# A depthwise convolution between two engines: half of its taps summed in PSUM, the other half and the gate moved to GpSimd

## The chip, the core and the metric

One core of a Trainium2 chip runs the whole network in one launch. The metric is the device time of that launch in microseconds (us), the median of three runs. TensorE (PE) multiplies matrices into PSUM; VectorE (DVE), ScalarE (ACT) and GpSimd (POOL) work element by element; SyncE (SP) only issues DMAs here. PSUM has eight banks of 512 fp32 columns.

## The reference, cut to what matters

Four residual blocks follow each other on 16 images of 192 channels and 56x56 pixels. The change lies in the second, the spectral block:

```python
x = x + _L1_conv_ref(_gn(x), ...)

def _L1_conv_ref(x, fft_filter, w_in, w_dw, w_out):
    t = jnp.einsum('bchw,oc->bohw', x, w_in)
    tp = t.reshape(b, hid, hb, P, wb, P)
    tf = jnp.fft.rfft2(tp, axes=(3, 5))
    tf = tf * fft_filter[None, :, None, :, None, :]
    tp = jnp.fft.irfft2(tf, s=(P, P), axes=(3, 5))
    t = tp.reshape(b, hid, h, w)
    t = jax.lax.conv_general_dilated(t, w_dw, window_strides=(1, 1), padding='SAME', feature_group_count=hid, ...)
    x1, x2 = (t[:, :hid // 2], t[:, hid // 2:])
    g = jax.nn.gelu(x1, approximate=False) * x2
    return jnp.einsum('bchw,oc->bohw', g, w_out)
```

`_gn` normalises over groups of six channels. The block that follows starts with a `_gn` of this block's result, so it needs a scale and a shift per image and channel.

## The kernel before

`build` runs six stages one after the other, each a block of its own: taps prepared, convolution l0, `spectral_block` (l1), `scan_block` (l2), a small stage and convolution l3. Between two stages all engines meet.

`spectral_block` works image by image (16), with the 192 channels as two halves of 96 partitions. `turns` calls `stage(g, p, done, left)` on each engine. In stage g the engines do the depthwise part of image g, the filter of image g + 1, and the gate, projection and statistics of image g - 1; `p` is the buffer of image g. A stage goes through NS + BEHIND = 19 slots (`s` or `k`). The filter cuts an image into 28 pairs of 8x8 patches, in 16 batches of two pairs (every fourth of one):

- PE `filter_image` (L920 on): in slot s the input projection T(s) (L931), the transform Z(s - 1) (L938) and the inverse Y(s - 3) (L949). `project` (L951) in slots 4 to 17 is the output projection O of 14 chunks of 448 pixels.
- ACT `keep` copies T(s) to SBUF (L1009) and Y(s - 3) into a padded image `ypad` (L1018). `normalise` (L1001), in slots 5, 9, 13 and 17, prepares image g + 2.
- DVE `scale_z` multiplies Z by the filter's gain (L1083).

T, Z, Y and O have two PSUM banks each, so each writer may be one batch ahead of its reader.

The depthwise 3x3 convolution is nine taps for each half of the channels. For the first half (h = 0) ACT makes the first tap of each half image (`first_tap`, L1023) and DVE adds the other eight in place in SBUF (`tap`, L1088, 1568 elements each, 16 instructions). For the second half ACT makes the first tap too, then `product` (L1028) writes one tap's product into one of two buffers `prod`, and POOL adds it to `acc` (L912), 14 times; two of its taps are DVE's (`tap_second`, also L1088). Then ACT's `gelu` (L1033) and DVE's `gate` (L1115) form g, PE projects, DVE adds the `residual` (L1123) and takes `statistics` (L1128, L1134).

The scale for the next block is made for image g - 2 within stage g by the class `Norm`: two small matmuls (L115, L128) in a corner of an O bank, eleven operations on 96x2 by DVE (L121 to L154, L1142, L1143), and a square root by ACT. SP stores it (`store_scale`).

The order on each engine is written out by hand: lists of slots (GELU, GATE, TAP0, POOL_AT, VECTOR_AT), within a slot the order of the lines in `stage`. SP's queue in a stage is: load of image g + 2, scale of image g - 2, store of image g - 1 in two halves, reload of image g for the residual in two halves.

Of the kernel before, what the change touches and what calls it, by code (L numbers as in the profile page):

```python
# [27 lines left out]
PX = H * W  # L28
# [717 lines left out]
def spectral_block(nc, spare, io, mid, const):  # L746
# [14 lines left out]
    VECTOR = [(0, t) for t in range(1, 2)] + [(1, t) for t in range(8, 9)]  # L761
    VECTOR_AT = (5, 14)
    NP, NV = len(POOL), len(VECTOR)
    MEAN, VAR, ROOT, SCALE = 5, 9, 11, 12
    NCH, CW = 7, PX // 7
    with ExitStack() as ctx:
# [27 lines left out]
        mv = sb("mv", [HC, NHALF, 2])  # L794
        nscale = sb("nscale", [HC, NHALF, 2])
# [12 lines left out]
        tap0, taps = [sem("tap0_0"), sem("tap0_1")], sem("taps_0")  # L808
        products, taps_pool, taps_dve = sem("tap_products"), sem("taps_1_pool"), sem("taps_1_dve")
        gelu_done, gated = sem("gelu"), sem("gated")  # L810
        o_done, added = sem("o_psum"), sem("residual_added")
        st_done = sem("stats6")
        scale_done, scale_stored = sem("next_scale"), sem("next_scale_stored")
        stored = [sem("stored0"), sem("stored1")]
        chain = Chain(sem("scale_chain"), 1)

        norm = Norm(nc, ctx, "l1_next", NHALF, g6[:], O[(MEAN - PROJECT) % 2][:, CW:CW + NHALF], GN_EPS)
# [4 lines left out]
        gn2b = mid["gn2"].rearrange("(h c) b v -> b c h v", h=NHALF)  # L822
# [13 lines left out]
        def seen(h, p, part, t):  # L836

            y, x = part * rows + t // 3, t % 3
            return image(h, p)[:, y:y + rows, x:x + W]

        @block.sync
        def _(sp):
# [27 lines left out]
            def store_scale(g):  # L870
                sp.wait_ge(scale_done, g + 1)
                met()
                sp.dma_start(of(gn2b, g), nscale[:]).then_inc(scale_stored, 16)

            def stage(g, p, done, left):
                if left >= 2:
                    load(g + 2)
                if done >= 2:
                    store_scale(g - 2)
                if done:  # L880
                    store(g - 1)
                load_res(g)

            sp.sem_inc(scale_stored, 16)
# [3 lines left out]
            store_scale(B - 2)  # L888
            store(B - 1)
            store_scale(B - 1)  # L890
            for o in range(NHALF):
                sp.wait_ge(stored[o], 16 * B)
            sp.wait_ge(scale_stored, 16 * B + 16)

        @block.gpsimd
        def _(pool):
# [4 lines left out]

            def stage(g, p, done, left):
                for q, (part, t) in enumerate(POOL):
                    if q == 0:
                        pool.wait_ge(tap0[1], PARTS * g + 1)
                    if q == NP // 2:
                        pool.wait_ge(taps_dve, NV * g + NV // 2)
                    if q not in (0, NP // 2):
                        pool.wait_ge(taps_pool, NP * g + q + 2)
# [4 lines left out]
            turns(pool, B, stage)  # L914

        @block.tensor
        def _(pe):
            mm = nc.tensor.matmul

            def filter_image(g, s):  # L920
# [12 lines left out]
                if 1 <= s <= NS:  # L933
# [3 lines left out]
                    wait(pe, z_kept, k - 1)  # L937
                    mm(Z[(s - 1) % 2][:, 0:n * C], dft[:], tc[:, (s - 1) % 2, 0:n * C], start=True, stop=True).then_inc(z_done, 1)  # L938
# [13 lines left out]
            def project(g, p, k):  # L952
# [4 lines left out]
                pe.wait_ge(added, 2 * NCH * g + k + 1)  # L957
                mm(O[k % 2][0:HC, 0:CW], w_out[:, o * HC:(o + 1) * HC], acc[:, p, 0, ch * CW:(ch + 1) * CW], start=True, stop=True).then_inc(o_done, 1)  # L958

            def stage(g, p, done, left):  # L960
                for s in range(NS + BEHIND):
# [4 lines left out]
                    if done >= 2 and s == MEAN:  # L966
                        norm.pe_mean(pe, g - 2, mv[:, :, 0])
                    if done >= 2 and s == VAR:
                        norm.pe_var(pe, g - 2)
# [7 lines left out]
            for g in (B - 2, B - 1):  # L977
                norm.pe_mean(pe, g, mv[:, :, 0], [(added, 2 * NCH * (g + 1) + 2)])
                norm.pe_var(pe, g)
                if g == B - 2:  # L980
                    for k in range(2 * NCH):
                        project(B - 1, 1, k)

        @block.scalar
        def _(act):
# [35 lines left out]
            def first_tap(g, p, h, part):  # L1021
                act.wait_ge(y_kept, NS * (g + 1))
                a_(acc_part(p, h, part), seen(h, p, part, 0), ACT.Copy, scale=w_dw[:, h, 0:1]).then_inc(tap0[h], 1)  # L1023
# [6 lines left out]
            def gelu(g, p, part):  # L1030
                act.wait_ge(taps, 8 * PARTS * (g + 1) - (PARTS - 1 - part))
# [3 lines left out]
            def stage(g, p, done, left):  # L1035
                for s in range(NS + BEHIND):
                    if s == BEHIND and left and done:
                        act.wait_ge(taps, 8 * PARTS * g)
                        act.wait_ge(taps_dve, NV * g)
# [3 lines left out]
                    if s == 0:  # L1043
                        first_tap(g, p, 0, 1)
                    if s in GELU and done:
                        gelu(g - 1, 1 - p, GELU.index(s))
                    if s in TAP0:
                        first_tap(g, p, 1, PARTS - 1 - TAP0.index(s))
                    if s in POOL_AT:
                        product(g, p, POOL_AT.index(s))  # L1050
                    if s == ROOT and done >= 2:
                        norm.act_root(act, g - 2)
                    if left >= 2 and s % (NS // PA) == 1 and s > 1:
                        normalise(g + 2, s // (NS // PA) - 1, True)
                if left:
                    if done:
                        act.wait_ge(o_done, 2 * NCH * g)
                    first_tap(g + 1, 1 - p, 0, 0)
# [7 lines left out]
            first_tap(0, 0, 0, 0)  # L1066
            turns(act, B, stage)
            norm.act_root(act, B - 2)
            for part in range(PARTS):
                gelu(B - 1, 1, part)  # L1070
            norm.act_root(act, B - 1)

        @block.vector
        def _(dve):
            v = nc.vector

            def scale_z(g, s):
# [5 lines left out]
                v.tensor_tensor(zc[:, s % 4, 0:n * C].rearrange("p (j o) -> p j o", o=C), Z[s % 2][:, 0:n * C].rearrange("p (j o) -> p j o", o=C),  # L1083
                                gain[:].unsqueeze(1).to_broadcast([128, n, C]), ALU.mult).then_inc(z_kept, 1)

            def accumulate(p, h, part, t):
                a = acc_part(p, h, part)
# [969 lines left out]
```

## Time and profile before

| | us |
|---|---|
| median of 3 runs | 9638.13 (9637.76 to 9644.46) |
| the profiled execution | 9643.01 |
| its span | 9641.3 |
| granted TensorE clock, mean | 0.936 |

In what follows an engine's busy time is the time in which one of its instructions ran; the brackets at the end of a row are the idle time before it and what ended it. Where instructions of an engine overlap a little, the sum of a group's durations is larger than the time the engine was busy. An image takes one turn of the loop, so what repeats once per image is divided by the images in the stretch.

### The profile page before, as it was taken

How to read it: one execution, taken by the hardware profiler on the slowest of the kernel's cores; microseconds unless marked ns; L12 is line 12 of the kernel's file. 1: busy time of each engine (PE TensorE's matmuls, PEld its weight loads, DVE VectorE, ACT ScalarE, POOL GpSimd, SP SyncE). 2: the span in 40 equal slices, each digit the busy share in tenths (PEclk: the TensorE clock that was granted, in tenths of full speed). 3: DMA queues.
4: the chain of work that ended last, by engine and by line, in shares of the span. 5: the costliest groups of instructions: out<-in, count | busy, mean ns of one | idle time of the engine just before them, and what ended most of it. 6: DMA issues, size and time to landing. Idle time of an engine off the chain costs nothing. (4 is left out here: it accounts for less than half of the span.)

```text
span 9641.3 us, 129403 instructions
## 1 busy us (share of the span) xinstructions
PE 8120.7 (84%) x37557; PEld 5007.7 (52%) x37557; DVE 7311.6 (76%) x7682; ACT 4784.2 (50%) x10492; POOL 4743.6 (49%) x1965
## 2 busy tenths in 40 slices
PE   7999999997666665588888888888888888799999
PEld 4666666665544454244444444444444444466666
DVE  3555555554999999799999999999999999833333
ACT  1222222223555555466666666666666666544444
POOL 0000000000757566587888888888888888600000
PEclk9999999998888887799999999999999999999999
DMA  5666666563232322222222222222322223244444
GB/s 138 152 148 152 149 144 158 141 159 96 49 90 60 90 60 70 81 76 83 75 82 76 81 76 81 76 81 75 83 77 80 78 79 82 66 125 123 125 122 114
DMA packets 333327, 952.73 MB, mean 99 GB/s; under 512 B 69201, under 2 KB 201201, under 8 KB 310897
## 3 DMA queue, kind: packets, MB, share of 16 engines
q1 hardware_dynamic: 310576, 789.77, 31.8%
q0 software_dynamic: 11264, 77.21, 3.4%
q10 hardware_dynamic: 10752, 77.10, 2.4%
q8 instruction: 322, 5.28, 0.2%
q14 instruction: 413, 3.38, 0.1%
HBM read 778.67 MB, written 165.21 MB: 98 GB/s over the span
## 5 line engine op out<-in xcount | busy, mean ns | idle before, releaser
L1671 POOL TENSOR_TENSOR l_hc<-l_h,l_crep 128x1176 f32<-128x1176 f32 x1024 | 2533.9, 2478 | 795.7 <-DVE l_h L1710 480.4
L433 PE MATMUL l_psum_conv<-l_hi,l_toep 112*128 112x432 f16 (+8 forms) x9600 | 2586.1, 332 | 10.4 <-issue 8.0
L1479 PE MATMUL l_psum_y<-l_hc,l_ident 128*128 128x392 f32 x6168 | 2278.1, 514 | 86.0 <-DVE l_y L1721 83.7
L1479 PEld LDWEIGHTS l_psum_y<-l_hc,l_ident 128*128 128x128 f32 x6168 | 1214.3, 200 | 974.7 <-issue 124.6
L433 PE MATMUL l_psum_conv<-l_lo,l_toep 112*128 112x416 f16 (+5 forms) x4800 | 1591.1, 331 | 0.0
L1710 DVE TENSOR_TENSOR_SCAN l_h<-l_decay,l_psum_dub 128x1179 f32<-128x1179 f32 x576 | 1502.8, 2609 | 53.5
L1575 ACT ACTIVATE l_decay<-l_delta,l_aneg 128x392 f32<-128x392 f32 x2313 | 1310.0, 610 | 1.2 <-POOL l_delta L1627 0.5
L912 POOL TENSOR_TENSOR l_acc<-l_acc,l_prod 96x1568 f32<-96x1568 f32 x224 | 1010.0, 4511 | 549.2 <-ACT l_prod L1028 534.0
L433 PEld LDWEIGHTS l_psum_conv<-l_hi,l_toep 112*128 112x128 f16 x9600 | 947.3, 99 | 612.1 <-issue 17.4
L1694 DVE TENSOR_TENSOR l_psum_dub<-l_du,l_psum_b 128x1179 f32<-128x1179 f32 x768 | 1067.1, 1389 | 72.3 <-ACT l_du L1562 39.2
L389 POOL DMA_DIRECT2D l_x<-in_x x32 | 16.5, 516 | 1982.9 <-DVEq L648 1928.3
L525 ACT ACTIVATE l_y<-l_psum_out 96x224 f32<-96x224 f32 x1792 | 533.1, 349 | 708.1 <-PE l_psum_out L457 637.5
L1088 DVE SCALAR_TENSOR_TENSOR l_acc<-l_ypad,l_w_dw,l_acc 96x1568 f32<-96x1568 f32 x288 | 873.1, 3041 | 0.0
L508 ACT ACTIVATE l_conv<-l_psum_conv 128x448 f32<-128x448 f32 x768 | 416.8, 543 | 837.7 <-PE l_psum_conv L433 837.5
L1472 PE MATMUL l_psum_b<-l_bcs,l_sel 128*128 128x393 bf16 x769 | 264.3, 344 | 614.5 <-DVE l_psum_dub L1694 608.7
L1705 DVE TENSOR_TENSOR_SCAN l_h<-l_psum_dub,l_state,l_dub_pool 128x392 f32<-128x392 f32 x672 | 648.1, 1014 | 81.0 <-ACT l_psum_dub L1580 80.5
L1654 POOL TENSOR_TENSOR l_dub_pool<-l_du,l_brep 128x1176 f32<-128x1176 f32 x256 | 633.3, 2474 | 0.0
L958 PE MATMUL l_psum_o<-l_acc,l_w_out 96*96 96x448 f32 x448 | 266.6, 686 | 421.4 <-DVE l_xres L1123 387.7
L615 DVE TENSOR_TENSOR l_lo<-l_psum_in,l_hi 112x384 f16<-112x384 f32 x448 | 247.1, 557 | 482.5 <-ACT l_hi L515 473.5
L433 PEld LDWEIGHTS l_psum_conv<-l_lo,l_toep 112*128 112x128 f16 x4800 | 470.8, 98 | 263.2 <-issue 2.5
L655 DVE SCALAR_TENSOR_TENSOR l_out<-l_y,l_coef,l_x 96x3136 f32<-96x3136 f32 x32 | 111.4, 3481 | 642.4 <-ACT l_y L525 642.4
L457 PE MATMUL l_psum_out<-l_ident,l_conv 128*96 128x128 f32 x3584 | 544.8, 275 | 31.2 <-ACT l_y L525 30.4
(235 smaller groups left out, 12283.7 us busy)
## 6 DMA issues: line engine op xcount, KB each, us to landing
l_toep<-taps_l SPq DMA_DIRECT2D x384, 645.8 KB
l_crep<-bc_seq SPq DMA_DIRECT2D x1028, 196.0 KB, 3.4
l_toep<-taps_l SPq DMA_DIRECT2D x384, 173.2 KB
l_brep<-bc_seq SPq DMA_DIRECT2D x514, 98.0 KB, 3.2
l_x<-x SPq DMA_DIRECT2D x132, 294.0 KB, 4.6
x<-l_xo SPq DMA_DIRECT2D x130, 294.0 KB, 3.5
l_x<-in_x POOLq DMA_DIRECT2D x32, 1176.0 KB, 8.3
x<-l_out ACTq DMA_DIRECT2D x32, 1176.0 KB, 8.7
```

The source lines that it names most:

```text
L433: last = mm(CV[j][:, i0 * B:(i0 + n) * B], rows_[:, r * PITCH:r * PITCH + OUT], img[:, p, i0 + d:i0 + d + n, c * B:(c + 1) * B], start=(d ...
L457: last = nc.tensor.transpose(BT[k % 2][0:GP, i * OUT:(i + 1) * OUT], conv[j][:, p, b * per + i, :], ident[:])
L525: last = nc.scalar.activation(y[k // nb][:, (k % nb) * BW:(k % nb + 1) * BW].rearrange("p (i r x) -> p i r x", r=2, x=W)[:, :, r, :], rows ...
L912: nc.gpsimd.tensor_tensor(a, a, prod[:, q % 2, :].rearrange("c (y x) -> c y x", x=W), ALU.add).then_inc(taps_pool, 1)
L1088: return v.scalar_tensor_tensor(a, seen(h, p, part, t), w_dw[:, h, t:t + 1], a, ALU.mult, ALU.add)
L1479: last = mm(Yb[k][:, 0:TS], ident[:], hc[:, n % RING, k, :], start=(n == 0), stop=(n == NST - 1))
L1575: a_(decay[:, m % 4, k, 1:TE], delta[:, j % 2, k, :], ACT.Exp, scale=aneg[:, k, n:n + 1]).then_inc(decay_done, 1)
L1654: nc.gpsimd.tensor_tensor(dubp[:], du[:, j % 2, :, 1:TE], brep[:, p % 2, :].unsqueeze(1).to_broadcast([128, ND, TS]), ALU.mult).then_inc(d ...
L1671: nc.gpsimd.tensor_tensor(hc[:, n % RING], h[:, n % 4, :, 1:TE], crep[:, q % CRING, n % CN, :].unsqueeze(1).to_broadcast([128, ND, TS]), A ...
L1694: v.tensor_tensor(row.rearrange("p (k x) -> p k x", k=ND) if fused(n) else Db[:, :, 0:TE], du[:, j % 2], Bb[:, 0:TE].unsqueeze(1).to_broad ...
L1705: v.tensor_tensor_scan(h[:, n % 4, k, 1:TE], Db[:, k, 0:TS], dubp[:, k, :], start, ALU.mult, ALU.add).then_inc(h_done, 1)
L1710: v.tensor_tensor_scan(h[:, n % 4].rearrange("p k x -> p (k x)"), decay[:, nth(n) % 4].rearrange("p k x -> p (k x)"), row, 0.0, ALU.mult, ...
```

## The change

- The first half's taps are no longer summed in SBUF. The image is cut into seven units of 8 rows (448 pixels). Two banks `A` in PSUM hold the running sums of two units: DVE writes the first tap there (`tensor_scalar`), adds seven in place, and the ninth goes to `acc` in SBUF. That is 63 instructions per image; 4 per slot in slots 0 to 3, then three or four.
- All taps of the second half but the first are POOL's (16 adds, products in slots 1 to 16), and so is the gate, as two multiplications behind the first and the second add of the next image. GELU stays in slots 0 and 1; the first taps of the second half move to slots 0 and 3.
- The banks for this come from Z and O, which have one each now: Z(s) waits for the scaling of Z(s - 1), O for the residual before it.
- The scale of the next block is not made per image. Mean and variance of each image are stored to DRAM (`mv2`); behind the last image all are loaded into one tile and one pass makes the 16 scales, which are stored at once.

The parts that the prediction speaks of (the rest are the same changes at the other ends of the waits):

```diff
-    GELU, GATE = (0, 1), (2, 3)
+    GELU, GATE = (0, 1), (1, 2)
-    TAP0 = (2, 3)
-    POOL = [(1, t) for t in range(1, 8)] + [(0, t) for t in range(2, 9)]
-    POOL_AT = tuple(range(3, 17))
+    TAP0 = (0, 3)
+    POOL = [(1, t) for t in range(1, 9)] + [(0, t) for t in range(1, 9)]
+    POOL_AT = tuple(range(1, 17))
+    UNITS = 7
+    ROWS = H // UNITS
+    VECTOR = [(u, t) for first in range(0, UNITS, 2) for t in range(9) for u in range(first, min(first + 2, UNITS))]
+    EARLY, PER = 4, 4
...
-        Z = [bank("psum_z0"), bank("psum_z1")]
+        Z = bank("psum_z")
-        O = [bank("psum_o0"), bank("psum_o1")]
+        O = bank("psum_o")
+        A = [bank("psum_a0"), bank("psum_a1")]
...
+            def gate(g, p, part):
+                pool.wait_ge(gelu_done, PARTS * g + part + 1)
+                pool.wait_ge(taps_pool, NP * (g + 1) + 2 if part == 0 else NP * (g + 1) - NP // 2 + 2)
+                x = slice(part * PX // PARTS, (part + 1) * PX // PARTS)
+                nc.gpsimd.tensor_tensor(acc[:, p, 0, x], acc[:, p, 0, x], acc[:, p, 1, x], ALU.mult).then_inc(gated, 1)
...
+                    if q in GATE and done:
+                        gate(g - 1, 1 - p, GATE.index(q))
...
-                    wait(pe, z_kept, k - 1)
+                    wait(pe, z_kept, k)
...
-                pe.wait_ge(added, 2 * NCH * g + k + 1)
+                pe.wait_ge(added, 2 * NCH * g + k + 2)
...
             def tap(g, p, m):
+                u, t = VECTOR[m]
+                y = A[u % 2][0:HC, 0:CW].rearrange("c (y x) -> c y x", x=W)
+                before = [q for q in range(m) if VECTOR[q][0] % 2 == u % 2]
+                wait(dve, taps, NV * g + (before[-1] + 1 if before else 0))
                 if t == 0:
+                    v.tensor_scalar(y, unit(0, p, u, t), w_dw[:, 0, t:t + 1], None, ALU.mult).then_inc(taps, 1)
                 else:
+                    to = y if t < 8 else acc[:, p, 0, u * CW:(u + 1) * CW].rearrange("c (y x) -> c y x", x=W)
+                    v.scalar_tensor_tensor(to, unit(0, p, u, t), w_dw[:, 0, t:t + 1], y, ALU.mult, ALU.add).then_inc(taps, 1)
...
+            sp.wait_ge(mv_moved, 16 * B + 32)
+            sp.dma_start(every[:].rearrange("c (h b) v -> c h b v", h=NHALF), mid["mv2"].rearrange("(h c) b v -> c h b v", h=NHALF)).then_inc(mv_moved, 16)
+            sp.wait_ge(scale_done, 2)
+            sp.dma_start(mid["gn2"].rearrange("(h c) b v -> c h b v", h=NHALF), nscale[:].rearrange("c (h b) v -> c h b v", h=NHALF)).then_inc(scale_stored, 16)
```

## Rows read from the trace of the kernel before

**Rows 1.** Busy time by windows: stretch, length, five engines, granted clock, DMA share, GB/s.
```profile
2668.56:3150.72 482.16, 310.92 (x1440) 237.32 (x1440) 460.72 (x391) 276.58 (x398) 314.46 (x70) 0.82 0.29 75
...
3953.60:8420.00 4466.40, 3728.44 (x10843) 2028.61 (x10843) 4207.63 (x3389) 2736.36 (x6107) 3599.92 (x1541) 0.95 0.28 78
```

**Rows 2.** Timeline of VectorE, the ends of three images (start, us, instruction, idle before).
```profile
2668.02 0.54 DVE L1134 BATCH_NORM_AGGREGATE l_mv<-l_st 96x2 f32<-96x42 f32 x2 [0.16 <-DVE l_st L1128]
...
3150.18 0.54 DVE L1134 BATCH_NORM_AGGREGATE l_mv<-l_st 96x2 f32<-96x42 f32 x2 [0.16 <-DVE l_st L1128]
...
3947.34 0.54 DVE L1134 BATCH_NORM_AGGREGATE l_mv<-l_st 96x2 f32<-96x42 f32 x2 [0.16 <-DVE l_st L1128]
```

**Rows 3.** Groups of VectorE in the same stretch (count, busy us, mean ns, idle).
```profile
L1088 DVE SCALAR_TENSOR_TENSOR l_acc<-l_ypad,l_w_dw,l_acc 96x1568 f32<-96x1568 f32 x90 | 261.8, 2917 | 0.0
L1128 DVE BATCH_NORM_STATS2 l_st<-l_xres 96x6 f32<-96x448 f32 x70 | 42.5, 612 | 0.0
L1123 DVE TENSOR_TENSOR l_xres<-l_xres,l_psum_o 96x448 f32<-96x448 f32 x70 | 42.2, 604 | 0.0
L1083 DVE TENSOR_TENSOR l_z<-l_psum_z,l_gain 128x384 f32<-128x384 f32 x80 | 39.1, 489 | 18.6 <-issue 13.8 <-PE l_psum_z L938 4.7
L1115 DVE TENSOR_TENSOR l_acc<-l_acc 96x1568 f32<-96x1568 f32 x10 | 34.4, 3439 | 0.0
L153 DVE TENSOR_SCALAR l_next_t<-l_next_t 96x2 f32<-96x2 f32 x5 | 16.8, 3351 | 0.2
...
L134 DVE TENSOR_SCALAR l_next_ve<-l_psum_o 96x2 f32<-96x2 f32 x5 | 0.7, 142 | 0.0
```

**Rows 4.** Timeline of all engines around an add of POOL.
```profile
2987.93 0.62 DVE L1123 TENSOR_TENSOR l_xres<-l_xres,l_psum_o 96x448 f32<-96x448 f32 x1
2988.16 3.50 POOL L912 TENSOR_TENSOR l_acc<-l_acc,l_prod 96x1568 f32<-96x1568 f32 x1 [2.93 <-ACT l_prod L1028]
2988.47 4.84 DVE L1088 SCALAR_TENSOR_TENSOR l_acc<-l_ypad,l_w_dw,l_acc 96x1568 f32<-96x1568 f32 x1
```

**Rows 5.** One line each, whole span: count, duration ns min/median/max, first and last start.
```profile
L912 POOL TENSOR_TENSOR l_acc<-l_acc,l_prod x224: 3479/4860/5100, 2408.5 to 3900.4; 96x1568 f32<-96x1568 f32 x112
...
L1123 DVE TENSOR_TENSOR l_xres<-l_xres,l_psum_o x224: 593/603/618, 2498.7 to 3945.9; 96x448 f32<-96x448 f32 x112
...
L1727 DVE SCALAR_TENSOR_TENSOR l_xo<-l_psum_p,l_vec,l_x x195: 597/601/627, 4058.8 to 8407.9; 128x392 f32<-128x392 f32 x195
...
L1671 POOL TENSOR_TENSOR l_hc<-l_h,l_crep x1024: 2387/2484/2580, 4013.3 to 8389.9; 128x1176 f32<-128x1176 f32 x171
```

**Rows 6.** Timeline of ScalarE: start of image 0, and a seam of two images.
```profile
2397.58 1.60 ACT L1023 ACTIVATE l_acc<-l_ypad,l_w_dw 96x1568 f32<-96x1568 f32 x1
...
3047.90 1.41 ACT L1001 ACTIVATE l_xn<-l_xin,l_gn 96x448 f32<-96x448 f32 x2
...
3053.10 0.47 ACT L1009 ACTIVATE l_t<-l_psum_t 128x384 f32<-128x384 f32 x1
...
3056.38 1.51 ACT L1033 ACTIVATE l_acc<-l_acc 96x1568 f32<-96x1568 f32 x1
...
3065.19 1.60 ACT L1028 ACTIVATE l_prod<-l_ypad,l_w_dw 96x1568 f32<-96x1568 f32 x1
```

**Rows 7.** Timeline of TensorE, a batch of two without a stop.
```profile
3066.83 1.46 PE L931 MATMUL l_psum_t<-l_w_in,l_xn 96*128 96x192 f32 x8
3068.13 0.81 PE L938 MATMUL l_psum_z<-l_t,l_dft 128*128 128x384 f32 x2
```

**Rows 8.** Timeline of TensorE, last image's projections.
```profile
3938.34 0.99 PE L958 MATMUL l_psum_o<-l_acc,l_w_out 96*96 96x448 f32 x2 [0.19 <-DVE l_xres L1123]
```

**Rows 9.** Timeline of SP's queue and of ScalarE's first normalise; start of the next stage.
```profile
3055.75 0.33 SPq L868 DMA_DIRECT2D x<-l_xres  x1
...
3083.45 2.16 ACT L1001 ACTIVATE l_xn<-l_xin,l_gn 96x896 f32<-96x896 f32 x2 [10.54 <-DMA l_gn<-gn]
...
3953.57 0.36 SPq L1338 DMA_DIRECT2D l_ident<-c_ident  x1
```

More of the change, by code:

```diff
@@ L839, in seen, with unit, taps_in @@
             return image(h, p)[:, y:y + rows, x:x + W]
+        def unit(h, p, u, t):
+            y, x = u * ROWS + t // 3, t % 3
+            return image(h, p)[:, y:y + ROWS, x:x + W]
+        def taps_in(k):
+            if k < EARLY:
+                return VECTOR[k * PER:(k + 1) * PER]
+            rest, slots = NV - EARLY * PER, NS + BEHIND - EARLY
+            return VECTOR[EARLY * PER + (k - EARLY) * rest // slots:EARLY * PER + (k - EARLY + 1) * rest // slots]
         @block.sync
@@ L914, in _ @@
             turns(pool, B, stage)
+            for part in range(PARTS):
+                gate(B - 1, 1, part)
         @block.tensor
@@ L936, in filter_image @@
                     pe.wait_ge(t_kept, k + 1)
[L937 to L938 removed]
+                    wait(pe, z_kept, k)
+                    mm(Z[:, 0:n * C], dft[:], tc[:, (s - 1) % 2, 0:n * C], start=True, stop=True).then_inc(z_done, 1)
                 if s >= BEHIND:
@@ L976, in _ @@
             turns(pe, B, stage)
[L977 to L982, printed above, removed]
+            for k in range(2 * NCH):
+                project(B - 1, 1, k)
+            pe.wait_ge(mv_moved, 16 * B + 48)
+            pe.wait_ge(t_kept, NS * B)
+            pe.sem_inc(norm.stats, 1)
+            norm.pe_mean(pe, 0, every[:, :, 0])
+            norm.pe_var(pe, 0)
         @block.scalar
@@ L1022, in first_tap @@
                 act.wait_ge(y_kept, NS * (g + 1))
-                a_(acc_part(p, h, part), seen(h, p, part, 0), ACT.Copy, scale=w_dw[:, h, 0:1]).then_inc(tap0[h], 1)
+                wait(act, gated, PARTS * (g - 1))
+                a_(acc_part(p, h, part), seen(h, p, part, 0), ACT.Copy, scale=w_dw[:, h, 0:1]).then_inc(tap0, 1)
             def product(g, p, q):
@@ L1030, in gelu @@
             def gelu(g, p, part):
-                act.wait_ge(taps, 8 * PARTS * (g + 1) - (PARTS - 1 - part))
+                act.wait_ge(taps, NV * g + PART_TAPS[part])
                 a = acc[:, p, 0, part * PX // PARTS:(part + 1) * PX // PARTS]
@@ L1173, in _ @@
             turns(dve, B, stage)
-            for g in (B - 2, B - 1):
-                norm.dve_spread(dve, g, mv[:, :, 0], mv[:, :, 1])
-                norm.dve_eps(dve, g)
-                next_scale(g)
-                if g == B - 2:
-                    for part in range(PARTS):
-                        gate(B - 1, 1, part)
-                    for k in range(2 * NCH):
-                        residual(B - 1, k)
-                        statistics(B - 1, k)
-                    image_statistics(B - 1)
+            for k in range(2 * NCH):
+                residual(B - 1, k)
+                statistics(B - 1, k)
+            image_statistics(B - 1, 1)
+            norm.dve_spread(dve, 0, every[:, :, 0], every[:, :, 1])
+            norm.dve_eps(dve, 0)
+            norm.dve_rstd(dve, 0)
+            v.tensor_copy(nscale[:, :, 0], norm.r[:]).then_inc(scale_done, 1)
+            v.scalar_tensor_tensor(nscale[:, :, 1], norm.mg[:], -1.0, norm.r[:], ALU.mult, ALU.mult).then_inc(scale_done, 1)
 PAIRS = B // 2
```

132 lines of the change are left out of this document (39 added, 93 removed).

## The prediction

> **What bounds the kernel now.** The change touches one of six stages, so I first asked what that stage costs and who sets its pace. The stage table by windows gives it [rows 1]: over 482.16 us of the spectral stage VectorE is busy 460.72, TensorE 310.92, POOL 314.46, ScalarE 276.58. The stretch holds five images, because the row that closes an image (the two aggregates of its statistics) stands at 2668.02 and again five images later at 3150.18 [rows 2]: 96.4 us an image, of which VectorE works 92. TensorE's granted clock is 0.82 there against 0.95 in the scan stage [rows 1], so part of the time it runs at the lower of its two levels, 1.2 instead of 2.4 GHz: it stops again and again to wait.
>
> The list of VectorE's groups over the same stretch says where its time goes [rows 3]: 90 taps of 1568 elements (18 an image) at 2917 ns, ten gates at 3439 ns, and tiny operations on 96x2 that take microseconds. Why they are so long is seen in the timeline [rows 4]. A GpSimd add starts at 2988.16 and runs 3.50 us; the tap issued 0.3 us later lasts 4.84 us, the length of the rest of the add and of its own work. The adds suffer in turn: 3479 ns at the shortest, 4860 in the median [rows 5]. So taps and adds take turns. Not every VectorE operation does: the residual add (image part and one PSUM operand, 448 elements) stays between 593 and 618 ns in all 224 executions [rows 5], though POOL is busy 65% of the stage. What VectorE pays is thus not arithmetic but the turn-taking of operations that work on SBUF alone: with two inputs as the taps, or with one, as the 96x2 scalar operation (3351 ns mean; the like operation that reads PSUM 142 [rows 3]).
>
> **VectorE's part of the change.** Removed per image: 18 taps (261.8/5 = 52.4 us), two gates (34.4/5 = 6.9), the per-image scale chain (its dearest row is 16.8/5 = 3.4). Kept: statistics 42.5, residual 42.2 and the scaling of Z 39.1, each over 5, with the aggregates 25.4 us together [rows 3]. Added: 63 taps of 448 elements, which read the image from SBUF and the sum from PSUM. No row has an operation whose PSUM input is also its output. The nearest rows: the residual add, 603 ns for the same 448 elements, and a scalar_tensor_tensor with one PSUM operand in the scan stage, 601 ns for 392, which scaled by length is 687 [rows 5]. I take 0.64, between the two, because the operation is the second's and the length the first's. The next operation starts 0.08 us before the end of one (residual at 2987.93 for 0.62, tap at 2988.47 [rows 4]), so a tap takes 0.56; with a little for its wait I count 0.58. That wait is for the tap two before, on the same bank, which has ended by then; only the seventh unit has no partner and waits 0.1 nine times. Sum: 63 x 0.58 + 25.4 = 62 us; with 0.687 and no overlap, 69.
>
> Here a rule speaks against the change. The Trainium skill, "VectorE: DVE Perf Modes", section on the TRN2 errata, charges VectorE a fixed latency per instruction, more for a PSUM source (120 cycles) than for SBUF (58), and advises tiles of at least 512 elements; the change makes 63 operations of 18. By that page an estimate per tap is (120 + 448)/0.96 = 592 ns, or 63 x 0.592 = 37.3 us: VectorE 62.7 by the rule, 62 by the rows. Either is less than the 52.4 us of the taps that go.
>
> **POOL's part.** It gets 16 adds and two gates instead of 14 adds, each 1568 elements from SBUF to SBUF. Undisturbed, an add takes 3.50 [rows 4] (shortest 3479 ns [rows 5]); with VectorE's taps out of its way I take that, plus 0.15 for the wait on its own predecessor: 3.65. Bounds: 5.10, the longest, and 3.31, the scan stage's 2484 ns for 1176 elements scaled by length [rows 5]. Eighteen make 65.7 us: POOL becomes the busiest engine.
>
> **Who feeds POOL at the seam of two images.** Products go through two buffers, so product 15 can start when add 13 ends; call this moment zero. POOL then has two adds, 7.3 us. ScalarE must do, in its order: product 15 (1.6), last normalise (1.4), two keeps of Y (of fewer columns than a keep of T; 0.8 I count), keep T (0.5), first tap (1.6), GELU (1.5), keep T, GELU, product 0: 11.0 us [rows 6]. So the period is 11.0 + 16 x 3.65 = 69.4 us, if nobody else is late. The removed square root and its table loads are on ScalarE, which has time left; I count nothing for them.
>
> **TensorE beside it.** With one bank for Z and one for O, TensorE and VectorE wait for each other in a ring: Z (0.81), its scaling (0.49 [rows 3]), residual (0.60), O (0.8, its 0.99 less the overlap), T (1.3, its start to Z's) and two semaphore steps of 0.2 [rows 7, 8] make 4.4 us a batch of two patches, about 3.2 for a single one, at full clock. Between the keeps of T 4 (18.4 after zero, behind product 2, which waits for add 0) and of T 15 (63.7, behind product 13, 5.7 before the next zero) POOL's pace leaves 45.3 us. Eight of the first and three of the second lie there: 44.8. At full clock it just fits. The clock now is 0.82; TensorE will stop less, so I take 0.88, half way to the scan stage's 0.95: the ring's 2.9 us of matmuls become 3.3, eight rings of 4.8 and three of 3.4 make 48.6, 3.3 late. Period 69.4 + 3.3 = **73 us**. With 0.82 it would be 75.
>
> **The SP queue.** Per image one store of means and variances (as small as the scale's store that it replaces) is moved ahead of the image stores, and its wait is met long before; the old one waited for the scale chain. The load of the image after next still follows the residual's reload: last store at 3055.75, image there at 3083.45 (it ends ScalarE's idle 10.54 us) [rows 9]: 27.7 us. By the order of VectorE's slots the last residual comes about 1.6 us after moment zero, so the image is there at 29.3; ScalarE wants it behind product 4, which follows add 2 (two gates and add 0 and 1 before it: 11.0 + 5 x 3.65 = 29.3) and 1.6 us of its own, at 30.9. It is 1.6 us early. I count nothing, but the cover is thin.
>
> **The ends.** Padded image 0 is complete at 2397.6 [rows 6]; keep, first tap, keep, product: first add at 2401.7 instead of 2408.5 [rows 5]. Fourteen adds to the first moment zero, 2452.8; 11.0 to the next image's first add, 2463.8; 14 periods of 73, 3485.8; then 16 adds and four gates, 73: 3558.8. The last image's 14 projections run with a single O bank: 0.99 + 0.2 + 0.6 + 0.2 = 2.0 us each at full clock [rows 8], more at first; three start before the last gate ends, so some 29 after it; statistics 1.3; then, new on the path, a store of means and variances and a reload of all, which no row shows; the old tail from the last aggregate's end (3947.88 [rows 2]) to the next stage's first DMA (3953.57 [rows 9]) is 5.7 and holds the scale chain and one store, so I put 2 us on each (bounds nothing and 5.7); then that tail again, 5.7. Sum 40: the stage ends at 3599, where it ended at 3953.57.
>
> **Sum:** 354 us less. The profiled execution is 9643.01 us (span 9641.3), 4.9 above the median 9638.13; against the median 9284 us. One us of period is 14 us. A measurement of this kernel can tell about 0.2%, 19 us, from no change.
>
> **Rivals.**
> 1. *VectorE becomes the bound.* Either the seven first taps per image take turns with POOL as the 96x2 scalar operation does (3.35 against 0.14: 7 x 3.2 = 22 us), or reading and writing one bank costs a second cycle (49 in-place taps x 448/0.96 = 23 us). Both give 62 + 23 = 85, with the seam 86: 13 more x 14, 9466 us. For it: no row shows either. Against the first: a first tap has a PSUM side too, as the 142 ns operation has. The Trainium skill, "Advanced Engine Details and Errata", section VectorE Performance Modes, wants source and destination both in SBUF for the mode with two ports, which a first tap into PSUM is not; by that half of this rival falls away, and no run here shows it. 12%.
> 2. *The transfer becomes the bound.* If the last residual comes 7 us later than I order it (VectorE's taps stand between the last residuals), the image comes 5 us late, POOL starves once per image, period 78 to 82: 9354 to 9410. For it: ScalarE waits 10.54 us for this load already. 14%.
> 3. *Cheaper.* Adds at 3.31, full clock: 11.0 + 16 x 3.46 = 66.4 and 1.7 late, 68: 9208. For it: the scan stage's adds; against: the same tile's shortest is 3479. 10%.
> 4. *Slower.* The change does not do what it says: taps with a PSUM sum still take turns. Each of POOL's 18 operations lets one tap pass, 18 x 4.23 = 76, the other 45 taps 26, the rest 25: a period of 127, 54 more than 73, some 760 us: 10040 us. It decides from a period of 98.3 (73 + 354/14). Against: 593 to 618 ns of the residual add. 4%.
> The forecast, period 69 to 78, 9228 to 9354, has 60%.
>
> **Numbers.** The range takes in the forecast, the cheaper case and the transfer: 9195 to 9425; out are 1 and 4, 16%. Faster by over 0.2%: all but rival 4 and a sliver.
>
> **What would show it.** Right: taps near 0.6 us without spread, POOL's adds at 3.5 and busy about 90% of a period near 73, a gap of about 4 us before add 0, clock near 0.9, stage end near 3600. Wrong: first taps or in-place taps over 1 us; ScalarE idle on the load of gn before the normalise; TensorE waiting on residuals for over 1 us a batch; adds still at 4.5.

## The result, and the profile after

The changed kernel takes 9293.97 us (median of 4 runs, 9288.49 to 9295.24) against 9639.14 for the kernel before beside it: a ratio of 0.964, 95% interval 0.9623 to 0.9657. The next stage's first DMA now issues at 3601.58 instead of 3953.57 [rows 9]. The spectral stage thus ends 352 us earlier; the two spans differ by 349.1, so the other stages together are 3 us longer.

Busy time by windows, five images of the changed kernel, with the columns of [rows 1]:

```profile
2607.88:2972.99 365.11, 287.88 (x1420) 219.26 (x1420) 304.27 (x545) 259.62 (x381) 315.86 (x90) 0.91 0.39 99
```

An image takes 73.0 us here instead of 96.4. VectorE works 60.9 of them (92 before), POOL 63.2; the granted clock is 0.91 instead of 0.82. VectorE's timeline shows the ends of images 0 and 12, which answer to [rows 2]:

```profile
2533.19 0.54 DVE L1133 BATCH_NORM_AGGREGATE l_mv<-l_st 96x2 f32<-96x42 f32 x2 [0.17 <-DVE l_st L1126]
...
3410.77 0.54 DVE L1133 BATCH_NORM_AGGREGATE l_mv<-l_st 96x2 f32<-96x42 f32 x2 [0.23 <-DVE l_st L1126]
```

Twelve periods in 877.58 us: 73.1 each. The lines of the taps, of POOL's adds and of its gates, over the whole span (count, duration ns min/median/max, first and last start; [rows 5]):

```profile
L1113 DVE SCALAR_TENSOR_TENSOR l_psum_a<-l_ypad,l_w_dw,l_psum_a x784: 666/678/686, 2400.4 to 3534.7; 96x448 f32<-96x448 f32 x196
L1113 DVE SCALAR_TENSOR_TENSOR l_acc<-l_ypad,l_w_dw,l_psum_a x112: 666/670/677, 2410.4 to 3535.5; 96x448 f32<-96x448 f32 x112
...
L1110 DVE TENSOR_SCALAR l_psum_a<-l_ypad,l_w_dw x112: 614/677/682, 2399.2 to 3528.4; 96x448 f32<-96x448 f32 x112
...
L938 POOL TENSOR_TENSOR l_acc<-l_acc,l_prod x256: 3484/3520/3538, 2400.9 to 3544.3; 96x1568 f32<-96x1568 f32 x128
...
L926 POOL TENSOR_TENSOR l_acc<-l_acc x32: 3479/3522/3542, 2466.1 to 3551.4; 96x1568 f32<-96x1568 f32 x32
```

Hardly any spread is left in them. An add was 4860 ns in the median [rows 5], a tap 2917 ns in the mean [rows 3]: the turn-taking is gone.

The seam of two images (product 15 of one to the first add of the next), timeline of ScalarE, then of POOL:

```profile
2885.96 1.59 ACT L1054 ACTIVATE l_prod<-l_ypad,l_w_dw 96x1568 f32<-96x1568 f32 x1
2888.40 0.45 ACT L1043 ACTIVATE l_ypad<-l_psum_y 96x128 f32<-96x128 f32 x2 [0.85 <-PE l_psum_y L977]
2888.74 1.40 ACT L1026 ACTIVATE l_xn<-l_xin,l_gn 96x448 f32<-96x448 f32 x2
2890.80 0.34 ACT L1043 ACTIVATE l_ypad<-l_psum_y 96x64 f32<-96x64 f32 x2 [0.66 <-PE l_psum_y L977]
2892.18 0.49 ACT L1034 ACTIVATE l_t<-l_psum_t 128x384 f32<-128x384 f32 x1 [1.04 <-PE l_psum_t L959]
...
2897.58 1.51 ACT L1059 ACTIVATE l_acc<-l_acc 96x1568 f32<-96x1568 f32 x1 [1.65 <-DVE l_acc L1113]
2899.00 1.59 ACT L1054 ACTIVATE l_prod<-l_ypad,l_w_dw 96x1568 f32<-96x1568 f32 x1
...
2918.13 1.60 ACT L1054 ACTIVATE l_prod<-l_ypad,l_w_dw 96x1568 f32<-96x1568 f32 x1 [4.39 <-POOL l_acc L938]
2920.09 2.16 ACT L1026 ACTIVATE l_xn<-l_xin,l_gn 96x896 f32<-96x896 f32 x2 [0.35 <-DMA l_gn<-gn]
```

```profile
2900.66 3.51 POOL L938 TENSOR_TENSOR l_acc<-l_acc,l_prod 96x1568 f32<-96x1568 f32 x1 [7.83 <-ACT l_prod L1054]
```

From product 15 (2885.96) to the next image's first add (2900.66) 14.7 us pass. Four waits that the forecast's chain did not hold add up to 4.2: two for Y, one for T, and 1.65 for the last tap ahead of the second GELU. Further on two things arrive together: ScalarE's product 4 waits 4.39 us for POOL, and behind it the first normalise waits 0.35 us for the image. SyncE's queue, same seam:

```profile
2892.47 0.33 SPq L884 DMA_DIRECT2D x<-l_xres  x1
2893.23 5.96 SPq L878 DMA_DIRECT2D l_xres<-x  x2
2899.52 0.33 SPq L870 DMA_DIRECT2D l_xin<-x  x1
```

Store, then the two reloads, then the image's load, which is thus issued 7.1 us behind the store. The middle of the image, timeline of TensorE:

```profile
2938.80 0.99 PE L986 MATMUL l_psum_o<-l_acc,l_w_out 96*96 96x448 f32 x2 [0.74 <-DVE l_xres L1121]
...
2942.26 0.99 PE L986 MATMUL l_psum_o<-l_acc,l_w_out 96*96 96x448 f32 x2 [0.30 <-DVE l_xres L1121]
```

Each projection O waits for the residual before it, as the single bank O demands. From slot 6 to slot 16 ScalarE's product moves from 2922.84 to 2960.10, 3.73 us a slot. POOL's adds in a row start 3.57 us apart (14 of them take 49.95 us in the last image, which has no filter beside it).

### The profile page after: what moved, and what is told of

Same layout as the page of the kernel before. It is cut to its first block and busy times, and to the rows that moved or that the text cites. A ratio compares the mean times of both kernels' runs of the same rounds, so it can differ in the third digit from the quotient of the medians.

```text
span 9292.2 us, 130377 instructions
## 1 busy us (share of the span) xinstructions
PE 8054.2 (87%) x37497; PEld 4948.0 (53%) x37497; DVE 6800.9 (73%) x8190; ACT 4734.5 (51%) x10442; POOL 4745.3 (51%) x2029
## 5 line engine op out<-in xcount | busy, mean ns | idle before, releaser
L938 POOL TENSOR_TENSOR l_acc<-l_acc,l_prod 96x1568 f32<-96x1568 f32 x256 | 900.0, 3518 | 198.5 <-ACT l_prod L1054 184.9
L1451 PEld LDWEIGHTS l_psum_b<-l_bcs,l_sel 128*128 128x128 bf16 x769 | 74.1, 96 | 948.5 <-DVE l_psum_dub L1673 923.1
L389 POOL DMA_DIRECT2D l_x<-x x32 | 19.1, 596 | 1025.8 <-DVEq L656 967.0
```

Source lines behind the costliest of these rows:

```text
L938: nc.gpsimd.tensor_tensor(a, a, prod[:, q % 2, :].rearrange("c (y x) -> c y x", x=W), ALU.add).then_inc(taps_pool, 1)
```

## The experiments

All ratios are to the kernel before, with 95% intervals; "period" is the mean of the first twelve distances between the aggregates, as above.

**e1: the change with its sums in SBUF.** The same units of 8 rows, but the running sum lies in `acc`.

```diff
-                y = A[u % 2][0:HC, 0:CW].rearrange("c (y x) -> c y x", x=W)
+                y = acc[:, p, 0, u * CW:(u + 1) * CW].rearrange("c (y x) -> c y x", x=W)
```

> The changed kernel with one edit: the same 63 taps of 448 elements keep their running sums in SBUF (in acc) instead of the two PSUM banks, so a tap has two SBUF inputs again. Theory (what the change removed is the turn-taking of VectorE and POOL): taps wait for POOL's adds again, one tap per POOL operation, a period of up to 127 us an image instead of 73, 9700 to 10050 us, taps over 1 us in the mean with a wide spread. Rival (the gain comes from the work that left VectorE and from the single scale pass; where the sum lies is incidental): taps stay near 0.68, 9280 to 9350 us.

Measured: 10002.25 us, ratio 1.0374 (1.0355 to 1.0392); period 117.9. The same lines in this kernel:

```profile
L1113 DVE SCALAR_TENSOR_TENSOR l_acc<-l_ypad,l_w_dw,l_acc x896: 662/675/3995, 2398.3 to 4252.7; 96x448 f32<-96x448 f32 x180
...
L1110 DVE TENSOR_SCALAR l_acc<-l_ypad,l_w_dw x112: 380/442/3776, 2397.6 to 4245.8; 96x448 f32<-96x448 f32 x112
```

Half of the taps are as fast as with PSUM (median 675 against 678 ns), but others last up to 3995, and over six images (2605.6 to 3310) the mean is 1461 ns against 679. POOL's timeline, then VectorE's, show three taps that take 7.44 us while two adds run, where three take 1.86 undisturbed:

```profile
2704.64 7.33 POOL L938 TENSOR_TENSOR l_acc<-l_acc,l_prod 96x1568 f32<-96x1568 f32 x2 [9.59 <-ACT l_prod L1054]
```

```profile
2705.61 7.44 DVE L1113 SCALAR_TENSOR_TENSOR l_acc<-l_ypad,l_w_dw,l_acc 96x448 f32<-96x448 f32 x3
```

So the cut into units, the gates on POOL and the single scale pass do not carry the change by themselves: without the sums in PSUM the kernel is slower than the one before.

**e2: the kernel before with the single scale pass alone** (means and variances stored per image, all 16 scales made at the end).

```diff
-                        norm.pe_mean(pe, g - 2, mv[:, :, 0])
...
+            norm.pe_mean(pe, 0, every[:, :, 0])
```

> The kernel before with the scale pass alone: means and variances stored per image, one pass over all images at the end; taps, gate and banks as before. Theory (VectorE is the bound, and the chain of tiny operations costs it some 12 us an image by waiting for POOL): a third to a half of the whole gain of 345 us, 9450 to 9550 us. Rival 1 (the taps then wait for POOL instead, as one operation passes per add whatever it is): under 60 us, 9580 to 9640. Rival 2 (the pass gives most of the gain): below 9400.

Measured: 9561.88 us, ratio 0.9917 (0.9902 to 0.9933); period 89.8 instead of 96.8 (the kernel before, same twelve distances). It is worth 80 us where the tiny operations take turns, between what the two views expected.

**e3: the taps earlier**, so that the last one is not late at the seam.

```diff
-    EARLY, PER = 4, 4
+    EARLY, PER = 8, 5
```

> The changed kernel with VectorE's taps moved earlier in a stage: 5 per slot in slots 0 to 7, the other 23 over slots 8 to 18. Theory (the seam of two images is longer than ScalarE's own 11 us because VectorE is late there: GELU waits for the last taps, O for the last residuals, Y and T behind it): 2 to 4 us an image less, 9230 to 9265 us, and POOL's gap before an image's first add shrinks from 7.8 towards 4. Rival (POOL's 18 operations set the period): no change, 9285 to 9300.

Measured: 9289.96 us, ratio 0.9635 (0.9621 to 0.9648); period 73.0. The wait for the tap is gone and nothing is gained. ScalarE's groups say where it went, here over twelve images, 2533.2 to 3410 us (count, busy us, mean ns, idle before), first the changed kernel, then e3:

```profile
L1026 ACT ACTIVATE l_xn<-l_xin,l_gn 96x896 f32<-96x896 f32 (+1 forms) x96 | 94.5, 1035 | 6.0 <-DMA l_gn<-gn 6.0
```

```profile
L1026 ACT ACTIVATE l_xn<-l_xin,l_gn 96x896 f32<-96x896 f32 (+1 forms) x96 | 94.4, 1032 | 10.8 <-DMA l_gn<-gn 10.8
```

The wait for the last tap was 19.8 us in these images and is 0.0 in e3. The wait for the image takes back 4.8 of it, so the transfer has no cover left; but the waits for T and Y grow as well, by 23.4 us together. The rival's time came true; its reason, that POOL's operations set the period, falls with e4.

**e4: two of the 16 adds cut to one row.**

```diff
-                    nc.gpsimd.tensor_tensor(a, a, prod[...], ALU.add).then_inc(taps_pool, 1)
+                    n = 1 if t == 8 else rows
+                    nc.gpsimd.tensor_tensor(a[:, 0:n], a[:, 0:n], prod[...][:, 0:n], ALU.add).then_inc(taps_pool, 1)
```

> The changed kernel with two of POOL's sixteen adds per image shortened from 28 rows to one (this leaves out the ninth tap of the second half on 27 of 28 rows); products, order and waits stay. POOL has 6.8 us less per image. Rival (POOL alone sets the period): 15 to 16 times 6.8, about 105 us less, near 9190. Theory (POOL, the seam's chain on ScalarE and the ring of TensorE and VectorE are about equally long, so that each only partly sets it): 30 to 65 us less, 9230 to 9265.

Measured: 9292.18 us, ratio 0.9636 (0.9621 to 0.9651); period 73.1. POOL has 6.4 us less to do per image (56.9 us of adds and gates instead of 63.3), and waits that much longer, nearly all of it for ScalarE's products. Its timeline shows the gap at the seam, 11.06 us where it was 7.83:

```profile
2899.15 3.51 POOL L939 TENSOR_TENSOR l_acc<-l_acc,l_prod 96x1568 f32<-96x1568 f32 x1 [11.06 <-ACT l_prod L1055]
```

POOL's sum does not set the period. Only one of the two short adds lies ahead of product 15, though; the other, the last of the image, runs beside ScalarE's seam. A second theory: two chains lead through the seam, POOL's with its two gates and the transfer's, and both end in slot 5; from there to slot 17 the ring of TensorE and VectorE sets the pace; its last residual frees the next store.

**e10: each image loaded twice**, the second time behind the first.

```diff
+                met()
+                sp.dma_start(xin[:], of(x1b, g)).then_inc(twice, 16)
+                sp.wait_ge(twice, 16 * g + 16)
                 met()
                 sp.dma_start(xin[:], of(x1b, g)).then_inc(x_in, 16)
```

> Each image is loaded twice, the second time when the first has landed, into the same place; the result is the same. Theory: the transfer is one of two loops that set the period (last residual, store, reload, load, normalise in slot 5), with 0.4 us of slack at most, so a load that takes some 8 to 12 us longer makes each of some 13 images longer by that: 9390 to 9460 us. Rival, the transfer is hidden, as the forecast had it when it counted nothing for it, with a cover of 1.6 us or more: the part over its cover alone is paid; with a cover of 10 us or more 9284 to 9304.

Measured: 9492.69 us, ratio 0.9844 (0.9829 to 0.9859); the mean of eleven periods is 87.1, 14.0 more. The direction is the theory's, the size above it: the second load costs more than the 8 to 12 us put on it. SyncE's queue, ScalarE's timeline, then ScalarE's group over ten images (2533.2 to 3410 us, as for e3):

```profile
2837.86 0.33 SPq L871 DMA_DIRECT2D l_xin<-x  x1
2857.96 0.33 SPq L874 DMA_DIRECT2D l_xin<-x  x1
```

```profile
2871.45 2.16 ACT L1030 ACTIVATE l_xn<-l_xin,l_gn 96x896 f32<-96x896 f32 x2 [13.54 <-DMA l_gn<-gn]
```

```profile
L1030 ACT ACTIVATE l_xn<-l_xin,l_gn 96x896 f32<-96x896 f32 (+1 forms) x81 | 79.8, 1034 | 136.0 <-DMA l_gn<-gn 136.0
```

The second load is issued when the first has landed, and 13.5 us later the normalise starts (2857.96 to 2871.45). That is 13.6 us of waiting an image against 14.0 more of period: the later image is paid in full.

**e5: the residual ahead of the scale pass** in each of VectorE's slots.

```diff
-                    if left and k < NS:
-                        scale_z(g + 1, k)
                     if done and 0 <= k - PROJECT < 2 * NCH:
                         residual(g - 1, k - PROJECT)
+                    if left and k < NS:
+                        scale_z(g + 1, k)
```

> In every slot VectorE adds the residual before it scales the filter's batch, instead of after. Theory: from slot 5 to slot 17 the period is made by a ring in which TensorE and VectorE hand the single bank of the filter and the single bank of the projection to each other, 3.5 to 3.9 us a slot, against 3.49 us of one GpSimd add; with the residual first TensorE has the projection's bank back sooner and the ring falls to GpSimd's pace, up to 3 us an image for some 14 images: 9245 to 9280 us. Rival A, the order within a slot is of no weight (VectorE's sum or the seam sets the period): 9284 to 9304. Rival B, the filter's batch is what TensorE waits for, so a later scale pass makes each slot longer by up to the residual's 0.6 us: 13 x 0.6 x 14 = 110, up to 9400.

Measured: 9250.30 us, ratio 0.9592 (0.9579 to 0.9605); period 70.1. The ring theory holds. TensorE's group of projections from 2533.2 to 3348 us, the changed kernel and then e5:

```profile
L986 PE MATMUL l_psum_o<-l_acc,l_w_out 96*96 96x448 f32 x309 | 156.4, 588 | 66.2 <-DVE l_xres L1121 63.4 <-POOL l_acc L926 0.6
```

```profile
L986 PE MATMUL l_psum_o<-l_acc,l_w_out 96*96 96x448 f32 x326 | 158.5, 568 | 25.4 <-DVE l_xres L1121 23.8 <-POOL l_acc L926 1.4
```

The wait for the residual falls from 63.4 to 23.8 us, and a slot (6 to 16, as above: 2905.37 to 2941.10) from 3.73 to 3.57 us, which is also the distance of POOL's adds in a row.

**e8: the load ahead of the second reload**, with e3's taps.

```diff
                 if left >= 2:
                     load(g + 2)
+                if done:
+                    load_res(g - 1, 1)
                 if done >= 2:
                     store_mv(g - 2, p)
                 if done:
-                    store(g - 1)
-                load_res(g)
+                    store(g - 1, 0)
+                load_res(g, 0)
+                if done:
+                    store(g - 1, 1)
```

> The taps are put early, as in e3_taps_early, and in SyncE's order the next image's load stands ahead of the reload of the second half of the residual, and the reload of the first half ahead of the store of the second; so the load waits for no store. Theory: in e3 what the earlier taps gave at the seam (the 1.65 us wait of the second GELU part) was taken back by a longer wait for the image (10.8 us in 12 images instead of 6.0); with the load some 6 us earlier this wait is 0 and the gain of 1 to 2 us an image stays: 9265 to 9280 us. Rival A, what holds slots 0 to 4 is GpSimd with its two gates, 0.35 us behind the transfer, and nothing is gained: 9284 to 9304, with the wait for the image at 0 all the same. Rival B, the second half of the residual comes too late because the load goes before it: slower than 9304.

Measured: 9278.47 us, ratio 0.9622 (0.9609 to 0.9635); period 72.3. The wait for the image is 0.0 in twelve images (10.8 in e3), and about half of the taps' gain of 1.65 us an image now stays (period 72.3 against 73.1 in the changed kernel): 11.5 us less than e3, just inside what was expected. By the intervals alone it is not apart from e3; the trace tells it.

**e7: the gates back on VectorE**, in slots 1 and 2.

```diff
-                    if q in GATE and done:
-                        gate(g - 1, 1 - p, GATE.index(q))
...
+                    if done and k in GATE:
+                        gate(g - 1, 1 - p, GATE.index(k))
```

> The two gates go back to VectorE, in slots 1 and 2; GpSimd does its 16 adds alone. Theory: GpSimd is not what sets the period over the whole image, but its two gates stand in slots 1 to 4, where ScalarE's third product waits 4.4 us for it; on VectorE, where a gate with both operands in SBUF takes turns with a GpSimd add, they cost 3.4 to 6.9 us each in slots 1 and 2, of which 5 to 6 us a image are idle: period 73 to 81, 9290 to 9400 us. Rival, GpSimd sets the period as the forecast said: 7 us an image less on GpSimd, 66 us a period, 9190 to 9240.

Measured: 9307.60 us, ratio 0.9653 (0.9639 to 0.9668); period 74.1. POOL works 58.7 us an image instead of 63.3 (not 7 us less: an add takes 3672 ns in the mean instead of 3519, beside gates that are on VectorE now). The kernel is no faster (14 us above the changed kernel, intervals that overlap), where POOL as the bound was expected to give 54 to 104 us: its sum is again not what holds. ScalarE's wait for the image is 26.3 us in this kernel's same stretch instead of 6.0: freed from POOL, the seam stands on the transfer.

**e9: e5 and e8 together.**

> e5_residual_first and e8_load_first together: the residual ahead of the scale pass on VectorE, the taps early, and the next image's load ahead of the second half's reload. Theory: the ring of slots 5 to 17 and the seam with the transfer follow one another in the same period, so their gains add: 9250 less the 11 to 20 us that e8 gave over e3 and over the changed kernel, 9225 to 9240 us, with GpSimd's adds back to back but for the seam. Rival, GpSimd is the bound after e5 alone, and a shorter seam gives nothing: 9240 to 9255.

Measured: 9230.42 us, ratio 0.9568 (0.9555 to 0.9581); period 68.4. The gains add, as the second theory wants: 20 us less than e5 alone.

**e11: e9 with e4's two short adds.**

> e9_all_three with two of the 16 GpSimd adds of an image cut to 1 row of 28 (left out: 27 of 28 rows of the ninth tap of the second half's channels), as in e4_two_adds_short. Theory: in the changed kernel the ring of TensorE and VectorE made the pace, so e4's 6.8 us an image of GpSimd bought nothing; with the ring mended GpSimd makes the pace, and the same cut buys 1 to 4 us an image, until VectorE's 62 to 66 us hold: 15 to 55 us below e9. Rival, GpSimd still doesn't set the period: within 10 us of e9.

Measured: 9219.91 us, ratio 0.9558 (0.9543 to 0.9572); period 68.1. At 10.5 us below e9 it falls between the two views; the period moves by 0.3 us of 6.8, and half of the 10.5 lies in the last image, where POOL works without the filter (from its predecessor's aggregates to its own 45.9 us instead of 51.5). So the theory failed: even then POOL's sum does not set the period.

**e12: e9 with the gates on VectorE.**

> e9_all_three with both gates on VectorE in slots 1 and 2, as in e7_gate_vector, where a gate took 2.06 us there and the wait for the image grew to 26.3 us in 12 images. Theory: with the transfer out of the way GpSimd's 16 adds (56 us) leave VectorE as the bound, 62 to 66 us and 4 us of gates, a period of 66 to 70: 9190 to 9240 us. Rival, the gates on VectorE stand in the seam and push the ring's first slots, as in e7, where the time rose by 14 us against the changed kernel: 9240 to 9260.

Measured: 9283.29 us, ratio 0.9623 (0.961 to 0.9636); period 72.6, worse than both views. VectorE's timeline in slot 1, up to the scale pass of slot 2:

```profile
2890.02 3.04 DVE L1108 SCALAR_TENSOR_TENSOR l_psum_a<-l_ypad,l_w_dw,l_psum_a 96x448 f32<-96x448 f32 x5
2892.98 4.46 DVE L1114 TENSOR_TENSOR l_acc<-l_acc 96x1568 f32<-96x1568 f32 x1
2897.36 0.54 DVE L1093 TENSOR_TENSOR l_z<-l_psum_z,l_gain 128x384 f32<-128x384 f32 x1
```

A gate stands with five early taps between two scale passes, and lasts 4.46 us (the other gate of the image 1.77); the passes are 7.8 us apart (2889.55 to 2897.36) in that slot. The 4.2 us of period are not spread evenly: images without a turn of the loop take 69.0 us (66.6 in e9), those with one 76.3 to 78.2 (70.1 to 70.6). That the gates alone cause this is argued from the trace, not tried.

**e13: e9 with four images in a turn of the loop.** What still holds e9 shows in VectorE's timeline:

```profile
2869.68 0.54 DVE L1138 BATCH_NORM_AGGREGATE l_mv<-l_st 96x2 f32<-96x42 f32 x2 [0.25 <-DVE l_st L1131]
2936.90 0.54 DVE L1138 BATCH_NORM_AGGREGATE l_mv<-l_st 96x2 f32<-96x42 f32 x2 [0.23 <-DVE l_st L1131]
2944.92 0.56 DVE L1103 TENSOR_TENSOR l_z<-l_psum_z,l_gain 128x384 f32<-128x384 f32 x1 [7.47 <-issue]
3007.47 0.54 DVE L1138 BATCH_NORM_AGGREGATE l_mv<-l_st 96x2 f32<-96x42 f32 x2 [0.25 <-DVE l_st L1131]
```

Periods of 67.2 and 70.6 us alternate, and in the long one VectorE is idle for 7.47 us with no releaser.

```diff
-    with eng.Fori(0, (count - 4) // 2) as i:
-        stage(2 * i + 2, 0, 2, 2)
-        stage(2 * i + 3, 1, 2, 2)
+    with eng.Fori(0, (count - 4) // 4) as i:
+        for j in range(4):
+            stage(4 * i + 2 + j, j % 2, 2, 2)
```

> e9_all_three with four images in a turn of the loop instead of two: three turns in place of six. In e9 every second image takes 70.6 us and the others 66.6 to 67.2; in the long ones VectorE stands idle 7.0 to 7.5 us ahead of its first scale pass with no releaser in the trace, and TensorE waits for it. Theory: that is the price of the loop's turn, 3.7 us over a seam within a turn; with three turns fewer 11 us go: 9215 to 9224 us, and the idle time without a releaser shows at every fourth image. Rival, it belongs to one of the two halves of the buffers: every second image stays long, 9226 to 9235. On the other side: a longer body takes longer to come back to, over 9235.

Measured: 9209.06 us, ratio 0.9557 (0.9544 to 0.957); the two seams with such idle time left in the loop are at 2799.71 and 3071.56:

```profile
2799.71 0.56 DVE L1103 TENSOR_TENSOR l_z<-l_psum_z,l_gain 128x384 f32<-128x384 f32 x1 [7.39 <-issue]
...
3071.56 0.56 DVE L1103 TENSOR_TENSOR l_z<-l_psum_z,l_gain 128x384 f32<-128x384 f32 x1 [6.82 <-issue]
```

The idle time goes with the loop's turn, not with a half of the buffers. The medians differ by 21 us, but the kernel before was 10 us faster beside e13; by the ratios the step is 0.0011, 11 us as expected, though the intervals overlap. The traces bear out a part of it: twelve periods of 67.8 us in the mean instead of 68.4, 6.4 us together. This is the fastest version, ahead of both kernels of the case.

## Why the prediction was right or wrong

**VectorE, 62 us an image: right.** It works 60.9. A tap lasts 678 ns, not 640, at the upper of the two nearest rows (687 by length), but taps overlap more: VectorE's timeline has three in a row of 1.86 us, 0.59 from start to start, against the 0.58 counted:

```profile
2938.66 1.86 DVE L1113 SCALAR_TENSOR_TENSOR l_psum_a<-l_ypad,l_w_dw,l_psum_a 96x448 f32<-96x448 f32 x3
```

The Trainium skill, "VectorE: DVE Perf Modes", section on the TRN2 errata, gives (120 + 448)/0.96 = 592 ns by its fixed latency for a PSUM source: the trace agrees with it for the distance of two taps, not for the length of one.

**The turn-taking ends: right,** and e1 shows that the sum's place does it. Rival 1's halves both fell: the in-place tap costs 8 ns over one to SBUF (678 against 670), so there is no second cycle, and the first taps into PSUM do not take turns. The Trainium skill, "Advanced Engine Details and Errata", section VectorE Performance Modes, ties the two-port mode to source and destination in SBUF; for the first taps e1 and the changed kernel agree: 380 ns at the shortest and 3776 at the longest into SBUF, 614 to 682 into PSUM. The prediction's reading that whatever works on SBUF alone takes turns was too wide: the statistics, SBUF to SBUF, stay between 600 and 624 ns in all 224 executions of the kernel before. Rival 4's mechanism acts in e1, at a period of 117.9 instead of the 127 it was priced at (its 10040 us are close to e1's 10002 because e1 is also slow at its ends), and does not act in the changed kernel.

**The period, 73 us: right in size, in part by luck.** The forecast's sum has three stretches: 18.4 us from moment zero (product 15) to the keep of T 4, 48.6 us of ring to the keep of T 15, and 5.7 us to the next zero. POOL's pace is not in the middle one, as the ring was counted 3.3 us longer. ScalarE's timeline, for the image whose zero is 2885.96, shows the keeps of T 4, T 6 and T 15 and the next product 15:

```profile
2908.66 0.48 ACT L1034 ACTIVATE l_t<-l_psum_t 128x384 f32<-128x384 f32 x1
...
2922.16 0.47 ACT L1034 ACTIVATE l_t<-l_psum_t 128x384 f32<-128x384 f32 x1
...
2955.99 0.33 ACT L1034 ACTIVATE l_t<-l_psum_t 128x192 f32<-128x192 f32 x1
...
2960.10 1.59 ACT L1054 ACTIVATE l_prod<-l_ypad,l_w_dw 96x1568 f32<-96x1568 f32 x1
```

The stretches took 22.7, 47.3 and 4.1 us, 74.1 in this image (73.1 in the mean).

- The first failed: the step "ScalarE must do, in its order" summed ScalarE's work alone and left out 4.2 us of waits on TensorE and on the last tap. The seam took 14.7 us, not 11.0, and POOL's gap before add 0 is 7.83 us, not about 4.
- The second came out near its forecast because two errors cancel. From T 6 to T 15 the ring takes 33.8 us, where the forecast's six pairs at 4.8 and three singles at 3.4 make 39.0: the ring was counted 5.2 us too long. From T 4 to T 6, two pairs or 9.6 us in the forecast, 13.5 us pass, with the waits of product 4 for POOL (4.39) and of the normalise for the image (0.35) in them.
- The third is shorter, 4.1 instead of 5.7: products 14 and 15 wait for Y there (0.96 and 0.56 us, at 2957.28 and 2959.77) and not for POOL, whose adds in a row start 3.57 us apart, not 3.65.

That the ring sets the pace of its slots is right (3.73 us a slot against POOL's 3.57), and e5 shows it: its change of order takes 3.0 us off the period. POOL became the busiest engine, as forecast (63.2 us), and still its sum does not set the period: e4 takes 6.4 us from POOL for no gain.

**"I count nothing, but the cover is thin": this step failed.** The transfer itself was right (27.7 us from store to image, 27.6 measured, 2892.47 to 2920.09). But the last store came 6.5 us after product 15, not 1.6, and ScalarE wanted the image later too, so the two arrive 0.35 us apart. The cover is not 1.6 us but none: e10 pays the whole delay, and e3 loses a part of its gain to it. Rival 2's mechanism thus acts, with the store 4.9 us late instead of its 7; the period is the forecast's and not rival 2's 78 to 82, because POOL's chain to slot 5 ends only 0.35 us before the image is there.

**Clock.** 0.91 against the 0.88 taken: the choice half way between 0.82 and 0.95 was close.

**The ends: first add and last gate right, the tail too short.** The first add starts at 2400.9 (forecast 2401.7) and the last gate, whose start at 3551.4 stands above, ends at 3554.8 (3558.8). From there to the stage's end 46.8 us pass, not 40. TensorE's timeline of the last projections ([rows 8]), then SyncE's:

```profile
3551.45 1.81 PE L986 MATMUL l_psum_o<-l_acc,l_w_out 96*96 96x448 f32 x2 [21.73 <-POOL l_acc L926]
...
3582.16 1.81 PE L986 MATMUL l_psum_o<-l_acc,l_w_out 96*96 96x448 f32 x2 [0.71 <-DVE l_xres L1121]
3584.68 1.81 PE L986 MATMUL l_psum_o<-l_acc,l_w_out 96*96 96x448 f32 x2 [0.71 <-DVE l_xres L1121]
```

```profile
3588.61 0.33 SPq L889 DMA_DIRECT2D mv<-l_mv  x1
3593.69 0.34 SPq L908 DMA_DIRECT2D l_every<-mv  x1
3599.61 0.32 SPq L910 DMA_DIRECT2D gn<-l_nscale  x1
3601.58 0.36 SPq L1317 DMA_DIRECT2D l_ident<-c_ident  x1
```

A projection takes 1.81 us where it took 0.99, the length at the lower clock level, and all 14 take 1.78 to 1.81 us: 2.5 us a step instead of 2.0. TensorE had stood idle for 21.73 us before the first, but the projection ahead of that idle time (at 3527.91) took 1.81 us already. And the store of the last means took 5.1 us to its reload, not 2; 5.7 had been the upper bound.

**Left open.** What holds 66.6 us between two turns of the loop in e9 is not settled: POOL's sum is excluded by e11, where 6.3 us less of it an image bring 0.3 us of period, and VectorE works 60.2 of 68.6 us an image there (481.67 us in 549.12).

## What to carry to other kernels

When two engines take turns, give one of them an operand in another memory and look at what the freed time meets next: here a ring of single buffers, a transfer, late taps and a loop's turn together held 5 us of the period (73.1 to 67.8). A period that comes out as forecast does not show that its parts were right: compare it stretch by stretch, and shorten each supposed bound by itself; if nothing moves, it was another. In a ring of single banks put the operation that frees a bank first in its engine's order: exchanging two lines gave 44 us.

## What the runs showed of the hardware

- A VectorE instruction that reads and writes the same PSUM bank in place runs as fast as one that writes to SBUF (678 and 670 ns for 448 elements, 784 and 112 executions).
- Not every VectorE instruction on SBUF alone takes turns with GpSimd: the statistics (L1126), which read and write SBUF, last 616 ns in the mean beside adds that stay between 3484 and 3538.
- A turn of the loop leaves VectorE idle without a releaser for 6.8 to 7.5 us in e9 and e13, 5.2 to 5.6 in the changed kernel and 6.8 to 6.9 in the kernel before. In e9 the image with the turn is 3 to 4 us longer; in the changed kernel it is not the longer one (72.3 us against 74.1). TensorE waits for it, and its next Z takes twice as long as the one before, which is the length at the lower of its two levels. TensorE's timeline of the changed kernel:

```profile
2967.34 0.81 PE L966 MATMUL l_psum_z<-l_t,l_dft 128*128 128x384 f32 x2
...
2978.88 1.62 PE L966 MATMUL l_psum_z<-l_t,l_dft 128*128 128x384 f32 x2 [9.43 <-DVE l_z L1098]
```
